# Max rows of an attention kernel sent from GpSimd instead of SP, and the work beside the last group placed behind the half products

## The chip, the cores and the metric

The kernel runs on one core of one Trainium2 chip. The metric is the device time of one execution in microseconds. Three executions of the kernel before took 438.9, 440.17 and 441.08 us; their median is 440.17 us.

## The reference

One transformer layer on an input of 2 sequences of 1024 tokens with 128 channels. Attention has 16 heads of 8 channels; queries and keys are the input times a number per channel, values are the input itself. The feed-forward part mixes each token with the one before it (RWKV channel mix). Both are followed by a layer norm.

```python
x4 = inputs.reshape(B, T, 16, 8).transpose(0, 2, 1, 3)        # B = 2, T = 1024
q, k, v = x4 * rotation, x4 * entangle, x4
w = softmax(einsum('bhid,bhjd->bhij', q, k) / sqrt(8))
x = layernorm(x + einsum('bhij,bhjd->bhid', w, v))             # heads joined again
x_prev = x shifted by one token, zeros first
xr, xk = mu_r * x + (1 - mu_r) * x_prev, mu_k * x + (1 - mu_k) * x_prev
out = sigmoid(xr @ W_r.T) * (square(relu(xk @ W_k.T)) @ W_v.T)
x = layernorm(x + out)
```

## The kernel before

**Groups, steps and halves.** Four heads of one sequence are a group; there are 8 groups (NG). Each group is worked in 16 steps (STEPS), 8 for the first 512 queries and 8 for the second: half 0 and half 1. In a step TensorE makes four score tiles of 128 keys x 512 queries (`score_tile`, L419), one for each head, two in each of the step's two parts. ScalarE takes the exponential of each (L741). Two steps later TensorE multiplies them with the values (`weigh`, L433); each part of a step ends with such a half product, half of the queries for all four heads.

**The maximum.** The softmax needs each query's largest score. TensorE computes the scores a second time with the queries on the partitions (`max_half`, L401), 11 steps (LEAD) ahead of the score tiles, and VectorE reduces 1024 of them at a time (L787). When 16 of a half are there, GpSimd splits them into two parts (`split_max`), TensorE turns them (`turn_max`, L410, at steps 6 and 14), ScalarE copies them to `max_turned` (L687), and two DMAs write them as additional rows of `q_stack` (`store_max_rows`, L316), so that the next half's score tiles come out with the maximum already subtracted. TensorE waits for them (`max_row_landed`) before the first tile of each half, two steps behind `turn_max`.

**SP's order.** SP issues nearly all DMAs in one order written by hand, on one queue: inputs, stacks of group 0, the split queries and keys of sequence 0 to DRAM (L292, L295), the two mu columns, the max rows of half 0 of group 0, a wait until the parts of sequence 0 are stored, `load_stack` of group 1 (8 DMAs of 128 KB, L305 and L309), the parts of sequence 1, and a wait until those are stored. Then for each group n: `load_stack(n + 2)`, the max rows of half 1, the max rows of half 0 of the next group. Three stacks (BUF) are in turn. The groups of SP, TensorE, ScalarE and GpSimd are loops of two rounds with three groups in each, and single groups around them.

**Beside the last group.** From step 5 (FREE) of the last group on there are no maxima left to compute, and TensorE does the rest of the layer for the first 12 token tiles between the score tiles. `beside_last_group(place)` holds this work by place, five places for a step: turning the attention output back (`turn_attention`, L454, units that VectorE scales), turning h (`turn_h`, L467), the products `mix_k` (L478), `mix_r` (L486) and `mix_out` (L495). One place comes behind each of the four score tiles of a step, and the fifth behind the step's last half product. ScalarE's part (`before_exponential`) has places too: `copy_h` (L698) takes the turned h out of PSUM, `take_gate` (L703) the gate. Between `copy_h` and `mix_k` VectorE makes the difference of the tokens and the mixed rows (L874, L875). Lines of 992 to 1056 are GpSimd's: values staged for the next group (`stage_v`), the splits, and later the square roots and an addition.

Of the kernel before, what the change touches and what calls it, by code (L numbers as in the profile page):

```python
# [13 lines left out]
def build_attention_ffn(  # L14
# [33 lines left out]
    GH = 4  # L48
    GPB = H // GH
    NG = B * GPB  # L50
# [6 lines left out]
    PARTS = 2  # L57
    SIDE = P // 2
    PROD_ROWS = PARTS * PARTS * D
    MAX_ROW = SIDE - PARTS  # L60
# [10 lines left out]
    FREE = STEPS - LEAD  # L71
# [5 lines left out]
    FILLS = GH * STEPS + 2  # L77
    BUF = 3
# [14 lines left out]
    def turn_rank(n, which):  # L93
        return 1 + FILLS * n + (GH * TURN1 if which else GH * TURN0 + 1)
# [11 lines left out]
    with ExitStack() as ctx:  # L106
# [157 lines left out]
        def _(sp):  # L264
# [44 lines left out]
                        sp.dma_start(q_stack[SIDE * c:SIDE * c + PROD_ROWS, buf, half].rearrange("r h t -> r (h t)"),  # L309
                                     source.unsqueeze(0).to_broadcast([PARTS, PARTS * D, 2 * HALF])).then_inc(stack_landed[buf], 16)  # L310

            def store_max_rows(half, buf):

                for c in range(2):
                    first = SIDE * c + MAX_ROW
                    sp.dma_start(q_stack[first:first + PARTS, buf, half].rearrange("p h t -> p (h t)"),  # L316
                                 max_turned[16 * c:16 * (c + 1), half, :]).then_inc(max_row_landed[half], 16)

            sp.wait_ge(dve_rows_set, 1)
            sp.wait_ge(high_set, 3)  # L320
            for h in MAX_ORDER[0:2]:
# [17 lines left out]
            for c, w in enumerate((mu_r, mu_k)):  # L339
                sp.dma_start(columns[:, 2 + c:3 + c], w.rearrange("(c o) -> c o", o=1)).then_inc(columns_landed[1], 16)  # L340

            sp.wait_ge(ring_drained, 1)
            store_max_rows(0, 0)

            sp.wait_ge(parts_stored[0], 6 * 16)

            sp.wait_ge(pool_rows_set, 2 * BUF - 1)
# [8 lines left out]

            sp.wait_ge(parts_stored[1], 6 * 16)

            def group(n, j, load=True, last=False):
                if load:  # L360

                    sp.wait_ge(ring_filled, 1 + FILLS * n)
                    load_stack(n + 2, (j + 2) % BUF)

                sp.wait_ge(ring_drained, turn_rank(n, 1) + 1)
                store_max_rows(1, j % BUF)
                if not last:
                    sp.wait_ge(ring_drained, turn_rank(n, 0) + 1)
                    store_max_rows(0, (j + 1) % BUF)

            with sp.Fori(0, (NG - 2) // BUF) as k:
                for j in range(BUF):
                    group(k * BUF + j, j)
            group(NG - 2, (NG - 2) % BUF, load=False)
            group(NG - 1, (NG - 1) % BUF, load=False, last=True)

            for p in range(len(PIECES)):

# [8 lines left out]
        def _(pe):  # L387
# [111 lines left out]
            def beside_last_group(place):  # L499

                if 1 <= place < 9:
                    turn_attention(place - 1)
                elif place == 12:
                    turn_h(0)
                elif place == 16:
                    mix_k(0)
                elif place in (17, 18):
                    mix_r(0, place - 17)  # L510
                elif place in (20, 21):
                    mix_out(0, place - 20)

                elif place in (22, 23):
                    turn_attention(8 + place - 22)
                elif place == 24:
                    turn_h(1)
                elif place in (25, 26):
                    turn_attention(10 + place - 25)
                elif place == 29:  # L520
                    mix_k(1)
                elif place in (30, 31):
                    mix_r(1, place - 30)
                elif place in (34, 35):
                    mix_out(1, place - 34)
                elif place == 37:
                    turn_h(2)
                elif place == 41:
                    mix_k(2)
                elif place in (42, 43):  # L530
                    mix_r(2, place - 42)
                elif place in (46, 47):
                    mix_out(2, place - 46)

                elif place in (51, 52):
                    turn_attention(12 + place - 51, range(GPB - 1))
                elif place == 54:

                    pe.wait_ge(gate_done, 3)
                    pe.wait_ge(gated, 3)  # L540
                    turn_attention(14, range(GPB - 1))
                    turn_attention(15, range(GPB - 1))

            def group(n, j, next_loads, first=False, last=False):

                for s in range(STEPS):
                    if s % HS == 0:

                        pe.wait_ge(max_row_landed[s // HS], 32 * (n + 1))
                    if s == TURN1 or (s == TURN0 and not last):  # L550
                        half = 1 if s == TURN1 else 0

                        pe.wait_ge(max_split, SPLITS * (2 * n + (2 if half else 3)))

                        pe.wait_ge(ring_drained, turn_rank(n, half) - (RING - 1))
                        turn_max(half, turn_rank(0, half))
                    ahead = s + LEAD
                    for part in range(UNITS):
                        e = None
                        if ahead < STEPS:  # L560
                            e, group_of, buf = UNITS * ahead + part, n, j % BUF
                        elif not last:
                            e, group_of, buf = UNITS * (ahead - STEPS) + part, n + 1, (j + 1) % BUF
                            if e == 0:

                                pe.wait_ge(stack_landed[buf], loads_counted(buf, next_loads))
                        if e is not None:

                            pe.wait_ge(max_taken, GUNITS * group_of + e - 1)
                        for half in range(2):  # L570
                            u = GH * s + 2 * part + half
                            if e is not None:
                                max_half(e, buf, half)
                            score_tile(n, u, j, first, last)
                            if last and s >= FREE:
                                beside_last_group((s - FREE) * (GH + 1) + u % GH)
                        if part == 1 and s == 1:
                            pe.wait_ge(v_staged, n + 1)
                        if part == 1 and s % HS == 1 and not (first and s == 1):

                            pe.wait_ge(acc_saved, 2 * n + s // HS)
                        behind = s - 2 + part
                        if behind >= 0:
                            weigh(n, behind, j, 1 - part, last)
                        elif not first:
                            weigh(n - 1, STEPS + behind, j - 1, 1 - part)
                    if last and s >= FREE:
                        beside_last_group((s - FREE) * (GH + 1) + GH)


            pe.wait_ge(dve_rows_set, 1)
# [55 lines left out]
        def _(act):  # L647
# [63 lines left out]

            def before_exponential(place):

                if place == 13:
                    copy_h(0)
                elif place == 20:
                    take_gate(0)
                elif place == 25:
                    copy_h(1)
                elif place == 32:  # L720
                    take_gate(1)
                elif place == 38:
                    copy_h(2)
                elif place == 45:
                    take_gate(2)

            def group(n, j, first=False, last=False):
# [252 lines left out]
        def _(pool):  # L980
# [17 lines left out]
            def stage_v(n, buf):  # L998

                src = x_sb[:, :, :].rearrange("p (b t) (g c) -> p b t g c", b=B, g=GPB)[:, n // GPB, :, n % GPB, :]  # L1000
                nc.gpsimd.tensor_copy(v_aug[:, buf, :, :, 0:D], src.rearrange("p t (h d) -> p t h d", d=D)).then_inc(v_staged, 1)

            def split_max(n, half):

                done = SPLITS * (2 * n + half)
                parts = max_parts[:, half, 0:MAXROWS].rearrange("p (c a r) -> p c a r", c=2, a=PARTS)
                by_side = [m[:, half, :].rearrange("p (c r) -> p c r", c=2) for m in (neg_max, max_high)]

                pool.wait_ge(max_taken, GUNITS * n + GUNITS // 2 * (half + 1))
                nc.gpsimd.tensor_tensor(max_high[:, half, :], neg_max[:, half, :], no_max[:, :], ALU.add).then_inc(max_split, 1)  # L1010
                pool.wait_ge(max_split, done + 1)
                nc.gpsimd.tensor_tensor(parts[:, :, 0, :], by_side[1], no_max[:, :].rearrange("p (c r) -> p c r", c=2), ALU.add)\
                    .then_inc(max_split, 1)
                nc.gpsimd.tensor_tensor(parts[:, :, 1, :], by_side[0], by_side[1], ALU.subtract).then_inc(max_split, 1)
# [10 lines left out]
                                        qk_parts[:, 2 + which, 0, :], ALU.subtract).then_inc(pool_low_set, 1)  # L1025

            split_max(0, 0)

            def group(n, j):
                split_max(n, 1)  # L1030


                stage_v(n + 1, (j + 1) % BUF)
                split_max(n + 1, 0)

            with pool.Fori(0, (NG - 2) // BUF) as k:
                for j in range(BUF):
                    group(k * BUF + j, j)
            group(NG - 2, (NG - 2) % BUF)
            split_max(NG - 1, 1)  # L1040

            nc.gpsimd.memset(h_T[:, :, 0:1], 0.0).then_inc(tail_set, 1)
            nc.gpsimd.memset(minus_half[:, :], -0.5).then_inc(tail_set, 1)
# [51 lines left out]
```

## Time and profile before

| | |
|---|---|
| median of 3 runs | 440.17 us |
| profiled execution, its own time | 441.52 us |
| its span | 439.7 us |
| TensorE busy | 391.3 us (89%) |
| VectorE busy | 357.3 us (81%) |
| ScalarE busy | 307.4 us (70%) |
| GpSimd busy | 42.7 us (10%) |
| q1, the queue of SP | 9272 packets, 14.88 MB |
| q10, the queue of ScalarE | 480 packets, 0.26 MB |

The profiled execution is one more execution than the three, taken with the hardware profiler; all rows come from it, and times in them count from the start of its span. PE is TensorE's matmuls, PEld its weight loads, DVE VectorE, ACT ScalarE, POOL GpSimd; a q behind an engine's name (SPq) is its queue of instructions where DMAs are issued.

### The profile page before, as it was taken

The page shows a single profiled execution, that of the slowest core. Times are in us where ns is not written, and L with a number is a line of the kernel's source. Part 1 is how long each engine was busy: PE and PEld are TensorE (multiplying, and loading weights), DVE is VectorE, ACT ScalarE, POOL GpSimd, SP SyncE. Part 2 cuts the span into 40 slices and gives each one's busy share as a digit, 9 for nine tenths or more (in the row PEclk, how much of TensorE's full clock was granted, in tenths as well). Part 3 has the DMA queues.
Part 4 walks back from the last instruction along what each step waited for, and adds up shares of the span by engine and source line. Part 5 has one row for each costly group of instructions (what it writes and reads, how often), then busy time and mean ns, then how long its engine had stood idle before and what let it go on. Part 6 is the DMA issues. An engine that isn't in the chain of part 4 may idle for free.

```text
span 439.7 us, 9188 instructions
## 1 busy us (share of the span) xinstructions
PE 391.3 (89%) x3133; PEld 159.6 (36%) x3133; DVE 357.3 (81%) x414; ACT 307.4 (70%) x580; POOL 42.7 (10%) x88
## 2 busy tenths in 40 slices
PE   3589990599999999999979999999999999999954
PEld 2243430233333333333323333333333334454423
DVE  4489890399999999999967999999999997845656
ACT  3300780388888888888866888888888886556561
POOL 9510000000000000000000000000000000112221
PEclk9999995699999999999988999999999999999986
DMA  5460712001100200020011000200000000000020
GB/s 125 88 187 25 231 48 68 18 1 49 50 3 3 68 34 1 9 73 22 0 32 69 7 1 20 68 16 1 3 2 3 3 2 1 2 0 1 1 72 24
DMA packets 9795, 15.73 MB, mean 36 GB/s; under 512 B 1496, under 2 KB 6488, under 8 KB 9304
## 3 DMA queue, kind: packets, MB, share of 16 engines
q1 hardware_dynamic: 9272, 14.88, 11.4%
q8 instruction: 29, 0.48, 0.5%
q10 hardware_dynamic: 480, 0.26, 0.3%
q14 instruction: 14, 0.11, 0.1%
HBM read 8.59 MB, written 5.24 MB: 31 GB/s over the span
## 4 chain that ended last, share of the span: by engine, by line
PE 74%; DMA 7%; ACT 5%; DVE 5%; SPq 4%; issue 3%; ACTq 1%; POOL 0%; POOLq 0%; DVEq 0%
PE max_ps L401 32%; PE ring_ps L433 29%; PE ring_ps L419 6%; DMA q_parts<-qk_parts 3%; DVE neg_max L787 2%; DMA q_stack<-max_turned 2%; PE max_ps L454 2%; ACT attn_T L693 2%; ACT probs L741 2%; SPq L305 1%; SPq L309 1%; ACTq L659 1%; PE ring_ps L410 1%; PE max_ps L495 1%; PE max_ps L486 1%
## 5 line engine op out<-in xcount | busy, mean ns | idle before, releaser
L787 DVE TENSOR_REDUCE neg_max<-max_ps 128x1 f32<-128x1024 f32 x256 | 308.7, 1223 | 48.9 <-PE max_ps L401 47.8
L741 ACT ACTIVATE probs<-ring_ps 128x512 f32<-128x512 f32 x512 | 278.2, 597 | 84.9 <-PE ring_ps L419 65.1
L401 PE MATMUL max_ps<-k_stack,q_stack 62*128 62x512 f32 x512 | 196.2, 472 | 27.5 <-DMA q_stack<-max_turned 16.0
L419 PE MATMUL ring_ps<-q_stack,k_stack 64*128 64x512 f32 x512 | 194.5, 456 | 0.1
L433 PE MATMUL ring_ps<-probs,v_aug 128*32 128x256 f32 (+1 forms) x1920 | 162.4, 411 | 3.0 <-ACT attn_T L693 2.7
L401 PEld LDWEIGHTS max_ps<-k_stack,q_stack 62*128 62x128 f32 x512 | 83.0, 200 | 137.4 <-DVE neg_max L787 83.2
L419 PEld LDWEIGHTS ring_ps<-q_stack,k_stack 64*128 64x128 f32 x512 | 80.6, 189 | 17.6 <-ACT probs L741 10.3
L433 PEld LDWEIGHTS ring_ps<-probs,v_aug 128*32 128x32 f32 x1920 | 38.2, 108 | 87.2 <-ACT probs L741 63.7
L1010 POOL TENSOR_TENSOR max_high<-neg_max,no_max 128x16 bf16<-128x16 f32 x16 | 3.5, 220 | 331.5 <-DVE neg_max L787 331.5
L687 ACT ACTIVATE max_turned<-ring_ps 32x128 fp32r<-32x128 f32 x16 | 4.3, 267 | 13.5 <-PE ring_ps L410 13.5
L1049 POOL TENSOR_TENSOR rstd<-var_eps,minus_half 128x4 f32<-128x4 f32 (+1 forms) x10 | 9.0, 899 | 43.8 <-DVE var_eps L844 43.8
L653 ACT ACTIVATE qk_parts<-ring_ps,columns 128x512 fp32r<-128x512 f32 (+1 forms) x6 | 4.6, 830 | 10.6 <-issue 8.2
L693 ACT ACTIVATE attn_T<-ring_ps 128x512 f32 (+1 forms) x16 | 9.7, 605 | 3.4 <-PE ring_ps L433 3.4
L454 PE MATMUL max_ps<-ident,attn_T 128*128 128x128 f32 x64 | 10.4, 286 | 1.3 <-ACT attn_T L693 1.2
L454 PEld LDWEIGHTS max_ps<-ident,attn_T 128*128 128x128 f32 x64 | 6.7, 140 | 6.1 <-issue 4.3
L892 DVE SCALAR_TENSOR_TENSOR qk_whole<-gate,max_ps 128x512 f32<-128x512 f32 x3 | 2.1, 688 | 8.1 <-PE max_ps L495 8.1
L393 PE MATMUL ring_ps<-ident,x_sb 128*128 128x128 f32 x16 | 4.1, 428 | 4.7 <-DMA x_sb<-in_L_attn_inputs_dram 4.7
L709 ACT ACTIVATE y_sb<-qk_whole,neg_mean_rstd,rstd 128x128 f32<-128x128 f32 x14 | 5.8, 483 | 3.3 <-DVE neg_mean_rstd L912 3.3
L809 DVE RECIPROCAL recip_sum<-max_ps 128x32 f32<-128x32 f32 x6 | 2.1, 355 | 6.6 <-PE max_ps L454 6.6
L875 DVE SCALAR_TENSOR_TENSOR qk_parts<-qk_parts,columns,h_T 128x512 f32<-128x512 f32 (+1 forms) x10 | 6.1, 641 | 0.2
L777 DVE SCALAR_TENSOR_TENSOR qk_parts<-ring_ps,columns,qk_parts 128x512 fp32r<-128x512 f32 x4 | 2.7, 744 | 4.0 <-ACT qk_parts L653 4.0
L874 DVE TENSOR_TENSOR qk_parts<-h_T 128x512 f32<-128x512 f32 (+1 forms) x5 | 2.9, 585 | 3.0 <-ACT h_T L698 2.9
(68 smaller groups left out, 123.2 us busy)
## 6 DMA issues: line engine op xcount, KB each, us to landing
k_stack<-k_parts SPq DMA_DIRECT2D x28, 128.0 KB
q_stack<-q_parts SPq DMA_DIRECT2D x28, 128.0 KB
k_parts<-qk_parts SPq DMA_DIRECT2D x4, 512.0 KB, 4.4
q_parts<-qk_parts SPq DMA_DIRECT2D x8, 256.0 KB, 4.8
x_sb<-in_L_attn_inputs_dram SPq DMA_DIRECT2D x4, 256.0 KB, 3.7
out_dram<-y_sb SPq DMA_DIRECT2D x3, 256.0 KB, 2.3
k_stack<-qk_parts SPq DMA_DIRECT2D x8, 64.0 KB
q_stack<-max_turned SPq DMA_DIRECT2D x32, 8.0 KB
```

The lines of the kernel that those rows point to most:

```text
L305: sp.dma_start(k_stack[first:first + PARTS * D, buf].rearrange("r h t -> r (h t)"), source.unsqueeze(1).to_broadcast([D, PARTS, 2 * T])).t ...
L401: mm = nc.tensor.matmul(max_ps[:, e % 2, half, :], q_stack[first:first + MAX_ROW, buf, tile // HS2, h % 2, tile % HS2 * P:(tile % HS2 + 1) ...
L419: nc.tensor.matmul(ring_ps[:, slot(fill_rank(0, u, last)), :], k_stack[at:at + ALL_ROWS, j % BUF, h % 2, tile * P:(tile + 1) * P].bitcast( ...
L433: mm = nc.tensor.matmul(ring_ps[VW * h:VW * (h + 1), RING, columns_of], v_aug[:, j % BUF, tile, h, :], probs[:, (j + s) % PROBS, h, column ...
L454: tr = nc.tensor.transpose(turn_banks(unit)[:, tile % 2, g * P:(g + 1) * P], attn_T[:, b * GPB + g, token:token + P], ident[:, :])
L653: nc.scalar.activation(qk_parts[:, 2 * b + which, 0, tokens].bitcast(F32R), turned_x(b)[:, tokens], ACT.Identity, scale=columns[:, which:w ...
L693: nc.scalar.activation(attn_T[:, n, half * HALF:(half + 1) * HALF], acc_ps, ACT.Identity).then_inc(acc_saved, 1)
L709: nc.scalar.activation(o_sb[:, t, :], z_sb[:, t, :], ACT.Identity, scale=rstd[:, 1, t:t + 1], bias=neg_mean_rstd[:, t:t + 1]).then_inc(o_r ...
L741: nc.scalar.activation(probs[:, (j + s) % PROBS, SCORE_ORDER[h], :], ring_ps[:, slot(fill_rank(0, u, last)), :], ACT.Exp, scale=SCALE).the ...
L787: nc.vector.tensor_reduce(neg_max[:, tile // (NT // 2), column:column + 1], max_ps[:, e % 2, :, :].rearrange("p k t -> p (k t)"), AX.X, AL ...
L875: nc.vector.scalar_tensor_tensor(out=mixed[:, i, first:first + count], in0=change[:, first:first + count], scalar=columns[:, 2 + i:3 + i], ...
L1049: nc.gpsimd.tensor_tensor(rstd[:, norm, tiles_of(p)], var_eps[:, norm, tiles_of(p)], minus_half[:, 0:PIECES[p][1]], ALU.pow).then_inc(rstd ...
```

## The change

The two DMAs of each half's max rows are issued by GpSimd instead of SP, each pair behind the split of its own half, with the wait for ScalarE's copy now on GpSimd. SP keeps the loads and the stores. GpSimd's groups are written out one by one instead of a loop of two rounds. Beside the last group, TensorE no longer does a place's work behind each score tile: it makes both tiles of a part, then the half product, and then the work of two places (first part) or three (second part). Six places of the work are numbered anew (mix_k(2), mix_r(2), mix_out(2) on TensorE; copy_h(0), copy_h(2) and take_gate(2) on ScalarE).

```diff
--- SP
-            def store_max_rows(half, buf):
-                for c in range(2):
-                    first = SIDE * c + MAX_ROW
-                    sp.dma_start(q_stack[first:first + PARTS, buf, half].rearrange("p h t -> p (h t)"),
-                                 max_turned[16 * c:16 * (c + 1), half, :]).then_inc(max_row_landed[half], 16)
...
-            sp.wait_ge(ring_drained, 1)
-            store_max_rows(0, 0)
...
-            def group(n, j, load=True, last=False):
-                if load:
-                    sp.wait_ge(ring_filled, 1 + FILLS * n)
-                    load_stack(n + 2, (j + 2) % BUF)
-                sp.wait_ge(ring_drained, turn_rank(n, 1) + 1)
-                store_max_rows(1, j % BUF)
-                if not last:
-                    sp.wait_ge(ring_drained, turn_rank(n, 0) + 1)
-                    store_max_rows(0, (j + 1) % BUF)
+            def group(n, j):
+                sp.wait_ge(ring_filled, 1 + FILLS * n)
+                load_stack(n + 2, (j + 2) % BUF)
...
-            group(NG - 2, (NG - 2) % BUF, load=False)
-            group(NG - 1, (NG - 1) % BUF, load=False, last=True)
--- TensorE, beside_last_group
-                elif place == 41:
+                elif place == 42:
                     mix_k(2)
-                elif place in (42, 43):
-                    mix_r(2, place - 42)
-                elif place in (46, 47):
-                    mix_out(2, place - 46)
+                elif place in (43, 44):
+                    mix_r(2, place - 43)
+                elif place in (47, 48):
+                    mix_out(2, place - 47)
--- TensorE, group
                             score_tile(n, u, j, first, last)
-                            if last and s >= FREE:
-                                beside_last_group((s - FREE) * (GH + 1) + u % GH)
...
                             weigh(n - 1, STEPS + behind, j - 1, 1 - part)
-                    if last and s >= FREE:
-                        beside_last_group((s - FREE) * (GH + 1) + GH)
+                        if last and s >= FREE:
+                            for place in ((0, 1), (2, 3, 4))[part]:
+                                beside_last_group((s - FREE) * (GH + 1) + place)
--- ScalarE, before_exponential
-                if place == 13:
+                if place == 16:
                     copy_h(0)
...
-                elif place == 38:
+                elif place == 40:
                     copy_h(2)
-                elif place == 45:
+                elif place == 46:
                     take_gate(2)
--- GpSimd
+            def store_max_rows(half, buf, rank):
+                pool.wait_ge(ring_drained, rank + 1)
+                for c in range(2):
+                    first = SIDE * c + MAX_ROW
+                    pool.dma_start(q_stack[first:first + PARTS, buf, half].rearrange("p h t -> p (h t)"),
+                                 max_turned[16 * c:16 * (c + 1), half, :]).then_inc(max_row_landed[half], 16)
...
             split_max(0, 0)
+            store_max_rows(0, 0, 0)
             def group(n, j):
                 split_max(n, 1)
+                store_max_rows(1, j % BUF, turn_rank(n, 1))
                 stage_v(n + 1, (j + 1) % BUF)
                 split_max(n + 1, 0)
-            with pool.Fori(0, (NG - 2) // BUF) as k:
-                for j in range(BUF):
-                    group(k * BUF + j, j)
-            group(NG - 2, (NG - 2) % BUF)
+                store_max_rows(0, (j + 1) % BUF, turn_rank(n, 0))
+            for n in range(NG - 1):
+                group(n, n % BUF)
             split_max(NG - 1, 1)
+            store_max_rows(1, (NG - 1) % BUF, turn_rank(NG - 1, 1))
```

## Rows read from the trace of the kernel before

**Rows 1.** The page's costliest groups: busy us, mean ns, idle before and releaser.
```profile
L401 PE MATMUL max_ps<-k_stack,q_stack 62*128 62x512 f32 x512 | 196.2, 472 | 27.5 <-DMA q_stack<-max_turned 16.0
```

**Rows 2.** Stretches: busy us (count) of PE, PEld, DVE, ACT, POOL; clock, DMA share, GB/s.
```profile
67.00:81.60 14.60, 0.00 (x1) 0.00 (x1) 0.00 (x0) 0.00 (x0) 0.00 (x0) 0.53 0.18 59
81.60:85.00 3.40, 3.40 (x20) 1.29 (x24) 1.23 (x1) 1.48 (x3) 0.00 (x0) 0.50 0.00 0
140.70:181.40 40.70, 40.28 (x372) 15.14 (x372) 38.60 (x33) 35.73 (x69) 1.56 (x7) 1.00 0.09 28
366.00:420.00 54.00, 52.43 (x357) 26.01 (x359) 32.47 (x107) 30.40 (x54) 10.59 (x14) 1.00 0.01 1
```

**Rows 3.** Timeline around the hole: start, us, engine, line, what [idle before].
```profile
60.71 0.27 ACT L687 ACTIVATE max_turned<-ring_ps 32x128 fp32r<-32x128 f32 x1
...
63.46 1.76 SPq L305 DMA_DIRECT2D k_stack<-k_parts  x2
...
71.00 1.38 SPq L316 DMA_DIRECT2D q_stack<-max_turned  x2
...
81.60 0.79 PE L401 MATMUL max_ps<-k_stack,q_stack 62*128 62x512 f32 x1 [16.00 <-DMA q_stack<-max_turned]
```

**Rows 4.** DMA view, 63 to 82 us in 40 slices: GB/s moved.
```profile
GB/s 0 34 0 17 121 138 52 121 112 43 0 103 60 207 138 104 52 52 52 52 52 52 60 52 35 35 35 52 52 52 52 60 52 52 52 52 41 19 0 0
```

**Rows 5.** Timeline of an SP pair, and of an undisturbed half's copy and tile.
```profile
99.03 1.27 SPq L316 DMA_DIRECT2D q_stack<-max_turned  x2
...
119.11 0.27 ACT L687 ACTIVATE max_turned<-ring_ps 32x128 fp32r<-32x128 f32 x1
...
123.93 0.49 PE L401 MATMUL max_ps<-k_stack,q_stack 62*128 62x512 f32 x1
```

**Rows 6.** DMA view, 99 to 103.5 us in 40 slices: GB/s moved.
```profile
GB/s 0 0 0 0 0 0 0 0 0 0 0 27 36 9 0 0 0 27 36 9 0 0 0 0 0 0 0 0 0 0 0 0 0 0 0 0 0 0 0 0
```

**Rows 7.** Chain of waits near 14 us: start, us, what.
```profile
13.77 3.83 DMA q_stack<-qk_parts
```

**Rows 8.** Timeline of SP: the first loads in three groups.
```profile
103.53 1.70 SPq L305 DMA_DIRECT2D k_stack<-k_parts  x2
...
225.76 1.71 SPq L305 DMA_DIRECT2D k_stack<-k_parts  x2
...
272.00 0.75 SPq L305 DMA_DIRECT2D k_stack<-k_parts  x1
```

**Rows 9.** Timeline: SP's first max rows, and group 0's first score tile.
```profile
39.07 1.46 SPq L316 DMA_DIRECT2D q_stack<-max_turned  x2
...
43.83 0.79 PE L419 MATMUL ring_ps<-q_stack,k_stack 64*128 64x512 f32 x1
```

**Rows 10.** DMA view, tenths busy in 40 slices: 28 to 44, then 47 to 63 us.
```profile
DMA  9742000000000000000000000000000000081543
...
DMA  1999889999999999997321111111111111110000
```

**Rows 11.** Timeline beside the last group: TensorE, and ScalarE's copy_h(0).
```profile
369.59 0.49 PE L419 MATMUL ring_ps<-q_stack,k_stack 64*128 64x512 f32 x1
370.01 0.66 PE L454 MATMUL max_ps<-ident,attn_T 128*128 128x128 f32 x4
...
377.05 0.73 PE L419 MATMUL ring_ps<-q_stack,k_stack 64*128 64x512 f32 x2
377.70 0.64 PE L433 MATMUL ring_ps<-probs,v_aug 128*32 128x256 f32 x8
...
379.39 0.60 ACT L698 ACTIVATE h_T<-max_ps 128x512 f32<-128x512 f32 x1
...
381.55 1.13 PE L478 MATMUL max_ps<-qk_parts,w_T 128*128 128x512 f32 x2 [0.55 <-DVE qk_parts L875]
...
389.48 0.63 PE L454 MATMUL max_ps<-ident,attn_T 128*128 128x128 f32 x4 [0.38 <-ACT attn_T L693]
...
406.89 1.12 PE L478 MATMUL max_ps<-qk_parts,w_T 128*128 128x512 f32 x2 [0.56 <-DVE qk_parts L875]
```

## The prediction

> **What bounds the kernel now.** I began with the costliest groups of the page, sorted by busy time with the idle time before each. One wait of TensorE stands out there: 16.0 us before L401, ended by the DMA that writes the max rows [rows 1]. The table of stretches then divides the run. In an undisturbed group (40.7 us) TensorE is busy 40.28 us and VectorE 38.60 us, so TensorE's own order sets the pace; from 67.0 to 81.6 us no engine works; from 81.6 to 85.0 us TensorE runs at a granted clock of 0.50, its lower level of 1.2 GHz; beside the last group (366 to 420 us) TensorE is busy 52.43 of 54 us, while VectorE and ScalarE are at 32 and 30 us [rows 2]. Three things can be won: the hole, the slow stretch behind it, and TensorE's time beside the last group.
>
> The hole comes from SP's own order. ScalarE had the max rows of half 1 of group 0 ready at 60.71 + 0.27 = 60.98 us. SP stood in its wait for the stored parts until 63.46 us, issued the eight loads of group 2, and only at 71.00 us the max rows. On one queue behind those loads they landed at 81.60 us [rows 3]; until then the DMA view shows the queue moving some 50 GB/s, the tail of the loads [rows 4]. TensorE had nothing to do from 65.6 us on (81.60 less 16.0).
>
> **Part 1: the max rows go to GpSimd's queue.** SP loses 32 DMAs of about 0.62 us and 16 waits. The issue time itself is worth nothing, as SP has nothing urgent behind it in later groups. What matters is how late the rows come. GpSimd, busy 1.56 us in a group of 40.7 [rows 2], has its split done before TensorE can turn it, so it stands ready at 60.98 us, and TensorE needs the rows at 65.6 us. The same distance in an undisturbed half: rows ready at 119.11 + 0.27 = 119.38 us, first tile behind the wait at 123.93 us. So 4.55 us are allowed [rows 5].
>
> How long does the new way take? The trace has no DMA issued by GpSimd, so I bound it. From below: the SP pair. Issued at 99.03 us, right behind the copy, it moved its bytes in two short bursts of which the second ends near 101.2 us: 2.2 us [rows 5, 6]. From above: ScalarE's last DMA for the first stack took 3.83 us from its issue to its landing, beside other loads [rows 7]; two such in series with 0.7 us of issue each would be 9.1 us. I take 3.4 us, near the lower end, since these rows are the same 8 KB as SP's and only the start of each DMA can be longer; I allow 0.6 us for each. Then 3.4 is under 4.55 and no half waits.
>
> The Trainium skill ("DMA: Bandwidth & Descriptors", Specifications, and Anatomy of one DMA) speaks against this change: a DMA from GpSimd has its descriptors written in software, with about 1 us to the first byte against 0.6 us from SP or ScalarE, and some 2.0 us fixed for one. By it a pair would take about 4 us, an estimate, still inside the time allowed, but barely. No row of this trace shows it.
>
> So the hole of 16.0 us goes. With it goes the slow clock: from the restart at 81.60 us to the next group's loads at 103.53 us, which start with its first tile, 21.93 us passed, against 20.37 us for a normal half (three groups from 103.53 to 225.76 us, a sixth of 122.23) [rows 3, 8]. That is 1.6 us more; together 17.6 us.
>
> What is late next: the transfers that SP held back. It no longer waits at 39.07 us for the first max rows. The stored parts of sequence 0, which it waits for, were through by about 30 us (no byte moves from 29.6 to 40.3 us), so the loads of group 1, the stores of sequence 1 and the loads of group 2 all move forward by some 10 us. What they bring is needed only from step 5 of groups 0 and 1 on, so it gains nothing, but it has a cost: the stretch in which the DMA engines are nine tenths busy (47 to 55 us) moves to 37 to 45 us, on top of the first max rows, ready at 39.07 us and needed at 43.83 us [rows 9, 10]. Between 0 and 4 us; I take 1.0 us, near the lower end, because the pieces are few (32 of 512 B).
>
> GpSimd's new waits, for ScalarE's copy, hold back stage_v, needed ten steps later, and the split of the next half, whose input comes 20 us after the last; both are covered, as are the additional instructions of its unrolled loop. TensorE's own stop at its loop's end, a group of 46.24 us instead of 40.74 [rows 8], is untouched.
>
> **Part 2: beside the last group.** TensorE's cost is read from start to start. A score tile between other work takes 0.42 us (369.59 to 370.01 us), two in a row take 0.65 us (377.05 to 377.70 us); a pair not split saves 0.19 us [rows 11]. Of the 22 pairs from step 5 on, 14 are split now (work at places 2, 5, 7, 12, 17, 20, 22, 25, 30, 35, 37, 42, 47 and 52): 2.7 us. Two idle gaps close. Before mix_k(2) TensorE waits 0.56 us for the mixed rows (406.89 us); now two pairs and two half products lie between turn_h(2) and it, and ScalarE's copy comes before the next exponential. Before turn_attention(8) it waits 0.38 us for the saved sums (389.48 us); now two mix_out pieces, a pair and a half product cover the copy. One gap grows. From the start of copy_h(0) to mix_k(0) 381.55 - 379.39 = 2.16 us pass [rows 11], and copy_h(0) now comes behind one more exponential, about 1.0 us after turn_h(0) has ended (a tile of 0.42 us and an exponential as long as the copy, 0.6 us). So mix_k(0) can start 3.2 us after turn_h(0), while TensorE has one pair and one half product, 0.65 + 0.57 us, to do: 2.0 us of idle against 0.55 us now; 1.4 us lost. The net is 2.7 + 0.56 + 0.38 - 1.4 = 2.2 us gained. Its bounds: 3.6 us if mix_k(0) waits no longer than now; a loss of 1.4 us if the pairs gain nothing and the closed gaps open again at VectorE.
>
> **Sum.** Profiled execution 441.5 us (span 439.7): 441.5 - 17.6 + 1.0 - 2.2 = 422.7 us. The median of the runs, 440.2, lies 1.3 us lower; so 421.4, say 421.5 us.
>
> **Rivals.** *A, the new way takes longer than the time allowed.* What a landing takes beyond 4.55 us stops TensorE in each of 16 halves, and VectorE with it. It turns the change into a loss from 4.55 + 18.8/16 = 5.7 us on. For it: the upper end of 9.1 us, and that a stop also costs clock, as behind the hole. Against: only 8 KB on engines that are mostly idle. At 6.3 us: 16 x 1.75 = 28 us lost, 449 us. *A', a little late:* at 5.1 us, 16 x 0.55 = 9 us, 430 us.
>
> *B, the other queue does not free the rows.* The loads of group 2, now from about 53 us, need 17.4 us from the first issue to the last byte, as they did from 63.46 us [rows 3, 4], so until 70.5 us. If the max rows still end only with them, TensorE stands from 65.6 to 70.5 us: 4.9 us and some slow clock (at most the 1.6 us), 428 us. For it: the same engines serve all queues. The Trainium skill (same page, Queues, rings and completion order) says that each engine takes turns, packet by packet, between the rings that have work, which would leave a small delay only; no row here shows two rings at once in such a stretch.
>
> *C, part 2 gives nothing:* 424.9 of the profiled kind, 424 us.
>
> **Chances.** Forecast 0.60 (its own range 417 to 426); B 0.10; C 0.08; A' 0.09; A 0.13. Range for 8 in 10: 416 to 434 us, beyond which most of A lies. A measurement of this kernel can tell about 0.5% (2 us) from no change. Faster 0.86, same 0.02, slower 0.12.
>
> **What would show it.** The wait of 16.0 us gone and the granted clock at 1.00 from 55 to 100 us; SP's loads of group 1 from about 30.5 us; 4.55 us from each copy of the turned maxima to the tile behind the wait, and halves of 20.37 us. Halves of 21 us or more, with a wait on the max rows in each, are A; one wait of some 5 us near 66 us is B. In the tail: pairs of score tiles, about 2 us of idle before the first L478 and none before the third. The 1.0 us is wrong if the first tile of group 0 still starts at 43.8 us.

## The result, and the profile after

The changed kernel takes 423.5 us (median of 4 runs, 421.27 to 424.99) against 439.99 us (438.9 to 441.08): ratio 0.9621, 95% interval 0.9566 to 0.9676, some 16.5 us faster. Forecast were 421.5 us, range 416 to 434. The profiled execution has a span of 422.8 us against 439.7.

First the page's group of L382, which was L401 before (busy, mean ns, idle before and releaser), and the new group of GpSimd's DMAs; then the new queue.

```profile
L382 PE MATMUL max_ps<-k_stack,q_stack 62*128 62x512 f32 x512 | 194.8, 470 | 14.4 <-DMA q_stack<-qk_parts 6.5
L988 POOL DMA_DIRECT2D q_stack<-max_turned x32 | 18.3, 574 | 31.3 <-ACT max_turned L667 31.2
...
q0 software_dynamic: 1024, 0.28, 0.4%
```

The 16.0 us are off the line [rows 1]: 14.4 us of idle where 27.5 us stood, and its largest wait is an earlier DMA. The stretches show the clock now (columns as in [rows 2]):

```profile
20.00:36.00 16.00, 14.43 (x29) 6.47 (x27) 14.12 (x13) 1.51 (x3) 3.69 (x2) 0.50 0.59 166
...
54.00:82.00 28.00, 26.84 (x250) 10.06 (x254) 25.96 (x22) 23.71 (x46) 2.14 (x6) 1.00 0.12 40
342.90:367.20 24.30, 22.01 (x183) 10.14 (x179) 18.09 (x40) 16.39 (x32) 2.93 (x8) 1.00 0.01 2
367.20:374.20 7.00, 6.98 (x22) 3.48 (x22) 3.50 (x12) 1.72 (x4) 1.02 (x1) 0.52 0.00 0
```

No stretch without work is left near 66 us, and the clock is 1.00 there. A new slow stretch (0.52) stands at 367 us, beside the last group. The longest slow stretch of this execution is another one, at the start: 0.50 in every stretch read between 20 and 52 us, where the execution profiled before the change had 1.00. It cost nothing that the traces show: e3 below, the same kernel up to the last group, had 1.00 there and reached the same marks no sooner (first tile of group 0 at 45.81 against 45.84 us, group 0 done at 93.48 against 92.88 us). So the mean granted clock of an execution says little about its time; it matters where the clock is low.

The timeline has the marks that the prediction named: SP's loads, the pairs of max rows, the tile behind each wait.

```profile
30.02 1.53 SPq L305 DMA_DIRECT2D k_stack<-k_parts  x2
...
45.84 0.79 PE L382 MATMUL max_ps<-k_stack,q_stack 62*128 62x512 f32 x1 [1.80 <-DMA q_stack<-max_turned]
...
52.51 1.78 SPq L305 DMA_DIRECT2D k_stack<-k_parts  x2
...
68.41 0.50 PE L382 MATMUL max_ps<-k_stack,q_stack 62*128 62x512 f32 x1 [0.85 <-DMA q_stack<-max_turned]
...
104.47 0.27 ACT L667 ACTIVATE max_turned<-ring_ps 32x128 fp32r<-32x128 f32 x1
...
105.03 1.13 POOL L988 DMA_DIRECT2D q_stack<-max_turned  x2 [1.85 <-ACT max_turned L667]
...
109.29 0.49 PE L382 MATMUL max_ps<-k_stack,q_stack 62*128 62x512 f32 x1
```

An undisturbed half: rows ready at 104.74 us, GpSimd starts 0.29 us later, issues the second DMA 0.57 us behind the first, at 105.60 us, and the tile behind the wait starts at 109.29 us with no idle, 4.55 us after the copy as before [rows 5]. The view by tile says how long it takes from the start of an issue to the landing, and the chain of waits gives the late second DMA of the two pairs of group 0:

```profile
DMA to landing us min/median/max: 1.9/1.9/5.3
```

```profile
40.51 5.29 DMA q_stack<-max_turned
...
63.80 4.56 DMA q_stack<-max_turned
```

So the whole way takes 105.60 + 1.9 - 104.74 = 2.8 us in the normal case, 1.8 us less than allowed, and in the two pairs of group 0 it takes some 3.4 and 2.7 us more. These stop TensorE for 1.80 and 0.85 us. (Counted from the end of the second issue, 106.16 us, the way would be 3.3 us; e6's expectation counts so. The chain shows that the 1.9 us run from the start: GpSimd starts the late second DMA at 40.51 us, and 40.51 + 5.29 = 45.80 us is where the tile is released.)

**Where the 16.9 us of span came from.** ScalarE's copy of the sums (L693, now L673) of half 1 of group 0 stands at 107.53 us before and at 92.88 us after: 14.65 us. That is 16.0 of hole and 1.5 of slow clock (the copy of half 0 came 5.49 us after the tile behind the hole, and comes 4.03 us after the one at 68.41 us), less 2.0 us of later start (43.83 to 45.84 us; 0.42 us of it is there already at ScalarE's first copy of max rows, 38.78 against 39.20 us) and 0.85 us. From there to the last group 250.21 us stand against 250.06. Over the last group, from copy to copy, 63.41 us (357.74 to 421.15) have become 61.52 (342.94 to 404.46): 1.9 us. The rest, some 0.2 us, lies behind the last copy.

The last group's timeline, TensorE:

```profile
357.66 1.09 PE L435 MATMUL max_ps<-ident,attn_T 128*128 128x128 f32 x8
358.68 0.73 PE L400 MATMUL ring_ps<-q_stack,k_stack 64*128 64x512 f32 x2
...
364.63 0.64 PE L414 MATMUL ring_ps<-probs,v_aug 128*32 128x256 f32 x8
367.22 2.08 PE L459 MATMUL max_ps<-qk_parts,w_T 128*128 128x512 f32 x2 [1.95 <-DVE qk_parts L855]
369.23 1.22 PE L400 MATMUL ring_ps<-q_stack,k_stack 64*128 64x512 f32 x2
...
374.83 1.16 PE L476 MATMUL max_ps<-w_T,qk_parts 128*128 128x128 f32 x8
```

The stop of 1.95 us before mix_k(0) is the one that was worked out as 2.0. Not foreseen is what follows: from mix_k(0) to the first mix_out (L476) 7.61 us pass, with matmuls of nearly double duration.

### The profile page after: what moved, and what is told of

Same layout as the page of the kernel before. It is cut to its first block, busy times and chain, and to the rows that moved or that the text cites. A ratio compares the mean times of both kernels' runs of the same rounds, so it can differ in the third digit from the quotient of the medians.

```text
span 422.8 us, 9135 instructions
## 1 busy us (share of the span) xinstructions
PE 386.1 (91%) x3133; PEld 158.9 (38%) x3133; DVE 357.0 (84%) x414; ACT 305.5 (72%) x580; POOL 61.5 (15%) x120
## 4 chain that ended last, share of the span: by engine, by line
PE 80%; ACT 4%; DVE 4%; DMA 3%; issue 3%; POOL 3%; ACTq 1%; POOLq 0%; DVEq 0%
PE max_ps L382 35%; PE ring_ps L414 32%; PE ring_ps L400 6%; DVE neg_max L767 3%; DMA q_stack<-max_turned 2%; ACT probs L721 2%; ACT attn_T L673 2%; PE max_ps L435 2%; POOL q_stack L968 1%; DMA q_stack<-qk_parts 1%; PE max_ps L459 1%; PE max_ps L467 1%; PE ring_ps L391 1%; POOL k_stack L970 1%; PE max_ps L476 1%
## 5 line engine op out<-in xcount | busy, mean ns | idle before, releaser
L382 PE MATMUL max_ps<-k_stack,q_stack 62*128 62x512 f32 x512 | 194.8, 470 | 14.4 <-DMA q_stack<-qk_parts 6.5
L400 PE MATMUL ring_ps<-q_stack,k_stack 64*128 64x512 f32 x512 | 190.5, 452 | 0.1
L382 PEld LDWEIGHTS max_ps<-k_stack,q_stack 62*128 62x128 f32 x512 | 82.8, 199 | 122.9 <-DVE neg_max L767 83.8
L400 PEld LDWEIGHTS ring_ps<-q_stack,k_stack 64*128 64x128 f32 x512 | 79.7, 189 | 13.7 <-ACT probs L721 9.0
L988 POOL DMA_DIRECT2D q_stack<-max_turned x32 | 18.3, 574 | 31.3 <-ACT max_turned L667 31.2
L673 ACT ACTIVATE attn_T<-ring_ps 128x512 f32 (+1 forms) x16 | 9.7, 605 | 2.7 <-PE ring_ps L414 2.7
L435 PE MATMUL max_ps<-ident,attn_T 128*128 128x128 f32 x64 | 8.9, 280 | 0.8 <-ACT attn_T L673 0.8
```

The costliest lines, as they stand in the source:

```text
L382: mm = nc.tensor.matmul(max_ps[:, e % 2, half, :], q_stack[first:first + MAX_ROW, buf, tile // HS2, h % 2, tile % HS2 * P:(tile % HS2 + 1) ...
L400: nc.tensor.matmul(ring_ps[:, slot(fill_rank(0, u, last)), :], k_stack[at:at + ALL_ROWS, j % BUF, h % 2, tile * P:(tile + 1) * P].bitcast( ...
L435: tr = nc.tensor.transpose(turn_banks(unit)[:, tile % 2, g * P:(g + 1) * P], attn_T[:, b * GPB + g, token:token + P], ident[:, :])
L673: nc.scalar.activation(attn_T[:, n, half * HALF:(half + 1) * HALF], acc_ps, ACT.Identity).then_inc(acc_saved, 1)
L988: pool.dma_start(q_stack[first:first + PARTS, buf, half].rearrange("p h t -> p (h t)"), max_turned[16 * c:16 * (c + 1), half, :]).then_inc ...
```

## The experiments

Each ratio is to the kernel before on the same chip.

**One part alone.** The first kernel has the change's part 1 and the old order beside the last group; the second the reverse, SP as before and part 2.

```diff
 # e1_part1: the changed kernel with
-                if last and s >= FREE: places (0, 1) or (2, 3, 4) behind weigh
+                if last and s >= FREE: one place behind each score tile, the fifth behind the step
 # e2_part2: the kernel before with the opposite edit, and the six new place numbers
```

> Part 1 alone: GpSimd sends the max rows, the work beside the last group stands where it stood before. Theory: part 1 carries 14.8 us, which is what the two traces differ by up to the last group (ScalarE's copies at 357.74 against 342.94 us), so about 425.3 us, ratio to before 0.966, and the hole and the slow clock behind it are gone. Rival: the two parts need each other, because the earlier arrival in the last group only pays with the new order there; then this stays above 428 us. If GpSimd's queue were the cause of the loss in group 0, first tile and second half start late here too: first tile at 45.8 us instead of 43.8.

Measured: 426.86 us (425.52 to 427.31), ratio 0.9676 (0.9655 to 0.9696). The hole is gone, and the first tile of group 0 starts at 46.78 us: the loss in group 0 belongs to part 1. This kernel has both the other queue and the earlier loads, so it doesn't say which of them delays the rows; e4 does.

> Part 2 alone: SP sends the max rows as before, the work beside the last group stands behind the half products. Theory: the hole of 16 us near 66 us is there as before, and the last group and what follows it take 1.9 to 2.1 us less (61.5 instead of 63.4 us between ScalarE's copies L693 of its two ends), so about 438.0 us, ratio 0.995. The wait of about 1.95 us before the first mix_k is in the trace, with slow matmuls behind it. Rival: part 2 gives nothing by itself and the 1.9 us come from a clock phase that only part 1 brings: 440 us.

Measured: 438.44 us (435.6 to 440.65), ratio 0.9938 (0.9914 to 0.9963). A gain of 0.6% is small, but its interval leaves out no change. The product of the two, 0.9616, is the ratio of the change, 0.9621: the parts add up, and part 1 carries some five sixths. That part 2 needs part 1 is refuted. The timeline of part 2 alone:

```profile
381.08 1.12 PE L478 MATMUL max_ps<-qk_parts,w_T 128*128 128x512 f32 x2 [1.95 <-DVE qk_parts L874]
382.14 0.73 PE L419 MATMUL ring_ps<-q_stack,k_stack 64*128 64x512 f32 x2
...
385.69 1.16 PE L495 MATMUL max_ps<-w_T,qk_parts 128*128 128x128 f32 x8
```

The same stop of 1.95 us, but no slow clock behind it: 4.61 us from mix_k(0) to mix_out where the changed kernel took 7.61. Here I had expected slow matmuls and there were none. The last group, from copy to copy, takes 58.51 us here (356.81 to 415.32), 3.0 us less than in the changed kernel. So the stop costs its own 2 us and, in some executions, another 3.0 us. The spread of the runs agrees only in part: this kernel's go over 5 us and e4's over 5.9, those of the kernels below without this stop over 1.3 to 2.4, but e6, which has the stop, spreads over 2.2 us only.

**The stop taken away.**

```diff
 # e3_mixk_later: the changed kernel with
-                elif place == 16:
+                elif place == 17:
                     mix_k(0)
-                elif place in (17, 18):
-                    mix_r(0, place - 17)
+                elif place in (18, 19):
+                    mix_r(0, place - 18)
...
-                if place == 16:
+                if place == 15:
                     copy_h(0)
```

> The changed kernel with the first mix_k and mix_r one place later (places 17, 18, 19 in place of 16, 17, 18) and ScalarE's copy_h(0) one exponential earlier (place 15 in place of 16). Theory: the stop of 1.95 us before the first mix_k goes, since two pairs and two half products lie between turn_h(0) and it, and with it the slow clock behind it, by which the matmuls from 367 to 374 us took about 3.0 us longer than the same ones elsewhere: 4.4 to 4.9 us less than the changed kernel, about 419 us. Rival 1: the slow clock there has nothing to do with the stop; then only 1.9 us go, 421.5 us. Rival 2: VectorE, not TensorE, sets the last group's length; then nothing goes, and the idle time shows up before a later product.

Measured: 419.72 us (417.6 to 420.04), ratio 0.9507 (0.9484 to 0.9531), 1.1 percentage points or 5 us below the change. Its timeline:

```profile
342.65 0.60 ACT L673 ACTIVATE attn_T<-ring_ps 128x512 f32<-128x512 f32 x1
...
365.57 0.64 PE L414 MATMUL ring_ps<-probs,v_aug 128*32 128x256 f32 x8
366.14 1.13 PE L459 MATMUL max_ps<-qk_parts,w_T 128*128 128x512 f32 x2
...
398.94 0.60 ACT L673 ACTIVATE attn_T<-ring_ps 128x512 f32<-128x512 f32 x1 [2.31 <-PE ring_ps L414]
```

mix_k(0) follows the half product at once, at full clock, and the last group takes 56.29 us instead of 61.52. With the stop the slow clock behind it is gone, and TensorE was what set the last group's length. The 61.52 us of the change, the 58.51 of e2 and these 56.29 split the gain of 5.2 us: 3.0 us of slow clock and some 2.2 us of stop.

**SP held back at the start.**

```diff
 # e4_sp_held: the changed kernel, SP, ahead of the loads of group 1
+            sp.wait_ge(ring_drained, 1)
             sp.wait_ge(parts_stored[0], 6 * 16)
```

> The changed kernel with one wait given back to SP: it doesn't start the loads of group 1 before ScalarE has copied the first max rows, as in the kernel before. Theory: the first two pairs landed 5.3 and 4.6 us after their issue, against 1.9 us for the others, because SP's transfers ran beside them; held back, both land in about 1.9 us, the first tile of group 0 starts near 44.2 us instead of 45.84, the 0.85 us before the tile at 68.41 us goes, and the time falls by 2.6 us to about 421 us. Rival 1: the first DMAs of GpSimd's queue are slow by themselves (a queue's first use), so nothing changes: 423.5 us. Rival 2: SP's loads, late again, now collide with a later pair or come too late for group 2: slower than the changed kernel.

Measured: 421.57 us (418.02 to 423.91), ratio 0.9537 (0.9496 to 0.9578); the change has 0.9621 (0.9566 to 0.9676). The two intervals touch, so the gain of this edit rests on the traces more than on the times. SP and TensorE at the start:

```profile
39.52 1.53 SPq L305 DMA_DIRECT2D k_stack<-k_parts  x2
...
44.28 0.76 PE L383 MATMUL max_ps<-k_stack,q_stack 62*128 62x512 f32 x1 [0.21 <-DVE neg_max L768]
...
65.45 0.49 PE L383 MATMUL max_ps<-k_stack,q_stack 62*128 62x512 f32 x1
```

The first tile starts when VectorE lets it, the second stop is gone too, and group 0 is done 2.97 us sooner (89.91 against 92.88 us). The second DMA of the second pair lands in 1.9 us again, where it took 4.56; that of the first pair takes 3.4 us instead of 5.29, still 1.5 us above the others, but inside the time allowed. SP's first loads, from 39.52 us on, run beside it: the expectation, 1.9 us for both, came out for one. So SP's transfers made the second pair late, and most of the first pair's delay too; a first use of the queue can explain at most the 1.5 us that are left. And moving SP's transfers forward by 10 us had brought nothing that is lost by holding them back.

**The order changed, the queue not.** All DMAs stay on SP.

```diff
 # e5_sp_order: the kernel before with
-            sp.wait_ge(parts_stored[1], 6 * 16)
             def group(n, j, load=True, last=False):
-                if load:
-                    sp.wait_ge(ring_filled, 1 + FILLS * n)
-                    load_stack(n + 2, (j + 2) % BUF)
                 sp.wait_ge(ring_drained, turn_rank(n, 1) + 1)
                 store_max_rows(1, j % BUF)
+                if load:
+                    sp.wait_ge(parts_stored[1], 6 * 16)
+                    load_stack(n + 2, (j + 2) % BUF)
```

> The kernel before, all DMAs still on SP, work beside the last group as before; only SP's order inside a group is changed: max rows of half 1, then the loads of group n + 2 (for group 0 behind the wait for the stored parts), then the max rows of half 0. Theory: the hole came from the order, not from the shared queue, so it goes without GpSimd: the rows of 60.9 us are issued at 61 us and land by 64 us, before 65.6. 16 us of hole and 1.5 us of slow clock less, 423 us, ratio 0.960; and as SP holds its loads back until 39 us, the first tile stays at 43.9 us, so this is 3 us faster than part 1 alone (ratio 0.968). Rival: the queue itself was the trouble; the rows, on one queue with the stores of sequence 1 that drain until 62.8 us and later with the loads of group n + 2, come late in group 0 or in every half 0: 427 us or more, with waits on the max rows in the list.

Measured: 422.5 us (422.35 to 423.81), ratio 0.9596 (0.957 to 0.9621), below part 1 alone (0.9676, 0.9655 to 0.9696).

```profile
60.90 1.41 SPq L316 DMA_DIRECT2D q_stack<-max_turned  x2
63.18 1.70 SPq L305 DMA_DIRECT2D k_stack<-k_parts  x2
...
65.43 0.49 PE L398 MATMUL max_ps<-k_stack,q_stack 62*128 62x512 f32 x1
```

The pair goes out right behind its copy, and the tile at 65.43 us has no idle before it. The hole was SP's order. The rival, that the shared queue was the trouble, is refuted. (The order also drops SP's own wait for `ring_filled`; the wait for the rows stands in its place. And SP still holds its loads back at the start, which part 1 alone does not: that is where this kernel is ahead, with group 0 done at 89.89 us against 93.99.)

**GpSimd made later.** Two additional memsets of GpSimd stand between copy and pair.

```diff
 # e6_pool_late: the changed kernel, store_max_rows
                 pool.wait_ge(ring_drained, rank + 1)
+                for _ in range(2):
+                    nc.gpsimd.memset(idle_sb[:, :], 0.0).then_inc(idle_set, 1)
+                    idle_count[0] += 1
+                    pool.wait_ge(idle_set, idle_count[0])
```

> The changed kernel with two memsets of GpSimd (928 columns of fp32, 0.8 to 0.9 us each, output used nowhere) between ScalarE's copy and each pair of max rows. From copy to landing took 3.3 us in the trace, and 4.55 us are allowed. Theory: the new way has 1.2 us to spare; with 1.8 us added each half is 0.5 to 0.6 us late, which stops TensorE 14 or 15 times: 8 to 9 us, 432 us, and halves of 20.9 to 21.0 us instead of 20.37. Rival 1: the landing is really later than the profile says and nothing is to spare: 1.8 us in each half, 27 us, 450 us. Rival 2: short stops are taken up by the slack of ScalarE and VectorE: under 3 us, 426 us.

Measured: 435.3 us (433.99 to 436.17), ratio 0.9877 (0.9842 to 0.9911). ScalarE's copies of the sums:

```profile
78.55 0.60 ACT L675 ACTIVATE attn_T<-ring_ps 128x512 f32<-128x512 f32 x1 [0.24 <-PE ring_ps L416]
...
204.73 0.60 ACT L675 ACTIVATE attn_T<-ring_ps 128x512 f32 x1
229.49 0.60 ACT L675 ACTIVATE attn_T<-ring_ps 128x512 f32 x1
...
354.39 0.60 ACT L675 ACTIVATE attn_T<-ring_ps 128x512 f32<-128x512 f32 x1
```

From 78.55 to 354.39 us lie 13 halves; without the one of TensorE's loop end (24.76 us) twelve take 20.92 us each on average, 0.55 us more than 20.37. The average is the expected 0.5 to 0.6, but hardly a half is like it. GpSimd issues 1.86 us later than in the changed kernel (from copy to first issue 2.15 us against 0.29). Of the twelve halves seven take 20.54 to 20.74 us, 0.2 to 0.4 us more, which fits a spare time of 1.6 to 1.8 us; five take 21.02 to 21.48 us, and in these the landing itself was late. The chain has one of each kind:

```profile
93.17 1.90 DMA q_stack<-max_turned
...
113.86 2.71 DMA q_stack<-max_turned
```

So the working behind the expectation, 1.2 us to spare, was wrong, and its figure was met by luck: landings of 2.3 to 2.7 us, which the spare time hides in the changed kernel, made up for it. What the experiment does show is that the time allowed is real: what exceeds it stops TensorE, by 0.93 us before the tile at 116.69 us (landing 2.71). The total came out 3 us above what I expected, because of the start. The two pairs of group 0, already late, had nothing to spare, and the first copy stands at 78.55 us where the changed kernel has 72.44, 6.1 us later: 3.6 us are the two landings (second pair at 71.95 against 68.36 us), and 2.5 us are slow clock behind the second stop, 2.68 us long (clock 0.55 from 72 to 79 us; the copy comes 6.56 us after the tile behind the stop, and 4.03 us in the changed kernel).

**Both mends, with and without GpSimd's queue.** The first kernel joins the edits of e3 and e4; the second has no DMA on GpSimd, but SP's new order, part 2 and the edit of e3.

> The changed kernel with both mends: SP holds its loads until the first max rows are copied, and the first mix_k one place later with copy_h(0) one exponential earlier. Theory: the two don't touch each other, so their ratios multiply: 0.9621 for the change, 0.9507 and 0.9537 with one mend each, gives 0.942 for both, 415.4 us. Rival: the gain of each was partly the clock's luck (the slow clock that follows a stop lasts longer or shorter from one kernel to the next); then it stays above 418 us.

Measured: 415.29 us (414.8 to 416.1), ratio 0.9432 (0.9405 to 0.9459).

> No GpSimd DMA at all: SP in the new order (max rows of half 1 ahead of the loads), part 2 of the change, and the first mix_k one place later. Theory: if the order was the whole cause, this equals the best kernel with GpSimd's queue, 415.5 us, ratio 0.942 to 0.944. Rival: GpSimd's queue is worth something of its own, since SP's pairs share a ring with the loads: at least 2 us slower than the kernel with both mends of this call.

Measured: 415.82 us (415.02 to 417.01), ratio 0.9436 (0.941 to 0.9463). The two can't be told apart. Either is 8 us faster than the change and 25 us faster than the kernel before; GpSimd's queue has no value of its own here.

## Why the prediction was right

**The hole (17.6 us).** Right in size and cause: 16.0 + 1.5 us are gone, and the allowed 4.55 us were 4.55 us. GpSimd's way, assumed at 3.4 us, took 2.8 us: the term was 0.6 us too long, on the side where it costs nothing. That it needed another queue was never said, but I didn't ask whether it did; e5 shows that SP's statements in another order do the same.

For a single DMA from GpSimd the Trainium skill ("DMA: Bandwidth & Descriptors", Anatomy of one DMA) gives some 2.0 us fixed, and the trace agrees with 1.9 us. My estimate of about 4 us for a pair, which took that twice, was too high by 1.2 us: the second DMA is issued 0.57 us behind the first and the two land 0.6 us apart, so they overlap, and only the issue time adds up.

**The earlier transfers (1.0 us of loss).** The mechanism was right, the term mis-sized. The first tile came at 45.84 us instead of 44.28 (e4), 1.6 us later. The second pair, which was rival B's place, cost 0.85 us and not 4.9: it landed at 68.4 us, while the loads of group 2 were still running, so the other queue did free the rows, only not without a delay. Together e4 wins 3.0 us back in group 0 (92.88 against 89.91 us), where 1.0 had been allowed. The cover that I named, engines mostly idle, was no cover for the second pair: from 60 to 66 us the DMA share was 0.15, and the pair was late all the same. The last section shows why a small share isn't enough.

**Part 2 (2.2 us gained).** 1.9 us in the trace, 2.7 us by the ratio of e2: right in sum, but by luck, through two errors of opposite sign. Right were the pairs (14 times 0.19 us), the closed gaps, and the stop (1.95 us against 2.0). Left out of the sum was that pieces of one kind pack closer when they follow each other: two transposes of four take 1.02 us (357.66 to 358.68 us), and apart they took 0.58 us each. Over all places that now adjoin this makes about 2.7 us, an estimate: it is what is left of the 4.9 us that e2's last group gained without slow clock (63.41 less 58.51) beyond the 2.2 us of the sum. With the last group at 56.29 us in e3, the gain without the stop is 7.1 us, twice the upper bound that I had set (3.6 us): that bound held for a step of the sum and not for the part. Left out on the other side was the clock behind the stop: 3.0 us. I had that mechanism in the rows, behind the hole and at the loop's end [rows 2, 8], and used it only for rival A.

**The rivals.** A did not come: 2.8 us against 4.55. Its rule does hold, as e6 shows: what exceeds the allowed time is paid in that half, with some 0.1 us on top (a half longer by 0.3 us where the tile behind the wait came 0.2 us late, by 1.1 where it came 1.0 us late). B came at a sixth of its price. C is refuted by e2.

## What to carry to other kernels

When one queue sends both bulk loads and small urgent rows, look first at which wait stands ahead of the urgent ones in the issuing engine's order; putting them ahead of the load gave as much as a second queue (e8 against e7), and here the second queue also set free the loads, which then run over the rows that they were meant not to hinder. A stop of TensorE of 2 us was worth 2 to 5 us here, since in some executions slow clock follows it: price it as a range. And work of one kind is cheaper side by side: count the changes from kind to kind on TensorE, not its matmuls alone.

## What the runs showed of the hardware that was not expected

A pair issued by GpSimd is not moved in the pieces that SP's pair is. The DMA view of 104.7 to 109.2 us in the changed kernel, total and GpSimd's queue:

```profile
DMA packets 77, 0.07 MB, mean 17 GB/s; under 512 B 62, under 2 KB 62, under 8 KB 76
...
q0 software_dynamic: 64, 0.02, 2.2%
```

SP's pair between 99 and 103.5 us before took 36 packets, 4 of them under 512 B, the others of 512 B. GpSimd's takes 64, of which only a few are large: the 16 KB go in 4 packets of 4 KB, and 60 others are of 32 or 4 bytes (28 and 32), 30 for each DMA. The Trainium skill ("DMA: Bandwidth & Descriptors", Why a DMA increments its semaphore by 16 and not by 1) says that all 16 engines report the end of a DMA from GpSimd, while one from SP or ScalarE is reported only by the engines that it uses; the many small packets agree. If a DMA needs a turn on each of the 16 engines, one busy engine is enough to make it late, whatever the others do.

The traces fit this. Of the second pair's packets in the changed kernel, 56 begin early, the four large ones among them, and eight small ones are left until after 67 us; the DMA view from 64.3 to 66.5 us has the first two lines, that from 66 to 68.4 us the others:

```profile
q1 hardware_dynamic: 30, 0.11, 12.8%
q0 software_dynamic: 56, 0.02, 4.2%
...
q1 hardware_dynamic: 31, 0.12, 12.7%
q8 instruction: 1, 0.02, 2.4%
q0 software_dynamic: 8, 0.00, 0.2%
```

SP's loads (q1) took 13% of the engines' time, the work of two engines of 16, so it wasn't want of bandwidth. In e6 the landings late by 0.4 to 0.8 us had no load of SP beside them at all, but one packet of 8 or 16 KB of the queues that the profile calls instruction. The DMA view of 113.86 to 116.6 us:

```profile
q0 software_dynamic: 64, 0.02, 4.1%
q8 instruction: 1, 0.02, 2.2%
```

Of e6's 13 pairs between 90 and 350 us, five have such a packet ahead of their last small one and land in 2.26 to 2.71 us; the other eight have none and land in 1.87 to 1.92 us. The trace doesn't name the engine of a packet, so that the late small packets are those of the busy engine is argued, not shown. My reason for the small loss at the start, 32 pieces of 512 B, was wrong in its count, and most likely in its kind: the number of engines that a DMA needs seems to matter here, not its bytes.

The same stop of 1.95 us was followed by a slow clock in three kernels' profiles (from 367 us in the changed kernel, and in e4 and e6, where the first two matmuls of mix_k took 2.08 and 2.07 us) and not in a fourth (e2, 1.12 us). Nor did every longer stop bring one: in e6 a stop of 3.26 us before the tile at 47.86 us was followed by a clock of 1.00, one of 2.68 us before the tile at 71.99 us by 0.55. What decides it stays open.
